# A recurrent cell whose two hand-overs between VectorE and ScalarE move to PSUM, with the background matmuls dealt out anew

### What does this kernel compute?

```python
# layer 0, conditioned: a1, b1, a2, b2 come from cond, rank 8
u = einsum('btd,bdr->btr', x, a2)
mid = gelu(einsum('btd,dl->btl', x, base_down) + einsum('btr,blr->btl', u, b2))
v = einsum('blr,btl->btr', b1, mid)
x1 = x + (x + einsum('btl,kl->btk', mid, base_up) + einsum('bkr,btr->btk', a1, v))
# layer 1: LSTM over 512 steps
xW = x1 @ Wx + b
for t in range(512):
    i, f, o, g = split(xW[:, t] + h @ Wh)      # sigmoid, sigmoid, sigmoid, tanh
    c = sigmoid(f) * c + sigmoid(i) * tanh(g)
    h = sigmoid(o) * tanh(c)
    out[:, t] = x1[:, t] + h
```

### What was edited?

The inputs of the gates go to the bank ps_ada[0], the tanh of the cell to the bank ps_turn, both in PSUM. The two banks held the rank products u and v and the table's x1; these now go to ps_flip (the bank ps_ada[1], where x and y are turned) and ps_mid (the bank ps_y, where mid is made), and three waits guard the sharing. The eighth step gets five table units where it had seven, the tenth to twelfth eight where they had seven, the last seven where it had eight.

```diff
-SLOT_SIZES = (6, 6, 6, 6, 8, 8, 8, 7, 7, 7, 7, 7, 7, 7, 7, 8)
+SLOT_SIZES = (6, 6, 6, 6, 8, 8, 8, 5, 7, 8, 8, 8, 7, 7, 7, 7)
...
         small = later(1)
-        inputs = [small[:, i * SLOT_W:i * SLOT_W + SLOT_W] for i in pair]
         prods = [small[:, 2 * SLOT_W + 2 * HG * i:2 * SLOT_W + 2 * HG * i + 2 * HG] for i in pair]
-        tanh_c = [small[:, 3 * SLOT_W + HG * i:3 * SLOT_W + HG * i + HG] for i in pair]
...
         ps_flip = ps_ada[1]
-        rank_x1_banks = ps_ada[0], ps_turn
+        tanh_c = [ps_turn[:, HG * i:HG * i + HG] for i in pair]
+        inputs = [ps_ada[0][:, i * SLOT_W:i * SLOT_W + SLOT_W] for i in pair]
+        rank_x1_banks = ps_flip, ps_mid
...
                     elif unit == "v":
                         if i == 0:
                             pe.wait_ge(prep_taken, m16 + TAKEN["mid"])
+                            if m16 > BT:
+                                pe.wait_ge(y_turned, m16 // BT - 1)
...
                 if n > 1:
                     pe.wait_ge(y_turned, n - 2)
+                    pe.wait_ge(prep_taken, (n - 1) * BT + TAKEN["v"])
...
                 pe.wait_ge(x_turned, min(n + 3, NB))
+                if n + 2 < NB:
+                    pe.wait_ge(prep_taken, (n + 2) * BT + TAKEN["u"])
```

### Where does the old version spend its time?

One profiled execution on the slowest core, in us unless ns is written; L12 is line 12 of the kernel. 1 busy time (PEld: TensorE's weight loads), 2 busy tenths in 40 slices (PEclk: granted clock), 3 DMA queues, 4 the chain that ended last, 5 costly groups with the idle time before them and its releaser, 6 DMA issues.

```text
span 2535.7 us, 168631 instructions
## 1 busy us (share of the span) xinstructions
PE 2354.6 (93%) x78753; PEld 2086.4 (82%) x78753; DVE 1879.4 (74%) x8102; ACT 563.3 (22%) x2178; POOL 36.7 (1%) x20
## 2 busy tenths in 40 slices
PE   4699999999999999999999999999999999999997
PEld 2388888888888888888888888888888888888886
DVE  2167777777777777777777777777777777777776
ACT  3112222222222222222222222222222222222221
POOL 3100000000000000000000000000000000000000
PEclk8899999999999999999999999999999999999999
DMA  9800000000000000000000000000000000000000
GB/s 378 347 9 13 13 6 11 13 13 13 13 12 5 13 13 13 13 13 10 8 13 13 13 13 13 8 10 13 13 13 13 12 6 12 13 13 13 9 8 7
DMA packets 30629, 72.88 MB, mean 29 GB/s; under 512 B 10756, under 2 KB 10976, under 8 KB 28904
## 3 DMA queue, kind: packets, MB, share of 16 engines
q1 hardware_dynamic: 25176, 51.18, 6.1%
q10 hardware_dynamic: 4496, 10.65, 1.1%
q0 software_dynamic: 256, 0.26, 0.0%
HBM read 53.67 MB, written 8.39 MB: 24 GB/s over the span
## 4 chain that ended last, share of the span: by engine, by line
PE 71%; DVE 23%; DMA 3%; issue 2%; SPq 0%; ACT 0%; DVEq 0%
PE ps_rec L518 57%; DVE xw L691 7%; PE ps_turn L442 5%; DVE w_sb L696 5%; PE ps_prep L442 5%; DMA w_sb<-in_L_cond_W_dram 3%; DVE w_sb L703 3%; DVE h_sb L718 3%; DVE gates L708 2%; DVE h_sb L713 2%; PE ps_y L442 2%; DVE h_sb L722 1%; PE ps_ada L442 1%; PE ps_ada L499 1%; PE ps_ada L492 1%
## 5 line engine op out<-in xcount | busy, mean ns | idle before, releaser
L518 PE MATMUL ps_rec<-wh_parts,h_sb 128*32 128x256 bf16 x49152 | 1461.3, 273 | 114.2 <-DVE h_sb L722 109.4
L518 PEld LDWEIGHTS ps_rec<-wh_parts,h_sb 128*32 128x32 bf16 x49152 | 1225.2, 97 | 336.1 <-DVE h_sb L722 278.7
L691 DVE STREAM_TRANSPOSE xw<-ps_rec 128x256 f32<-128x256 f32 x1024 | 469.0, 458 | 306.4 <-PE ps_rec L518 273.1
L358 ACT ACTIVATE gates<-w_sb 128x64 f32<-128x64 f32 x1024 | 263.3, 257 | 1348.5 <-DVE w_sb L696 1289.7
L442 PE MATMUL ps_prep<-pool_region,wx_sb 128*32 128x128 f32 x16384 | 497.1, 273 | 0.6 <-DVE pool_region L677 0.3
L442 PEld LDWEIGHTS ps_prep<-pool_region,wx_sb 128*32 128x32 f32 x16384 | 450.7, 110 | 2.2 <-DVE xw L685 0.9
L696 DVE TENSOR_REDUCE w_sb<-xw 128x64 f32<-128x256 f32 x1024 | 426.9, 417 | 17.6
L361 ACT ACTIVATE w_sb<-gates 128x16 f32<-128x16 f32 x1024 | 221.4, 216 | 515.9 <-DVE gates L708 515.9
L713 DVE SCALAR_TENSOR_TENSOR h_sb<-gates,w_sb 128x16 f32<-128x16 f32 x1024 | 197.9, 193 | 144.4 <-ACT w_sb L361 144.4
L718 DVE TENSOR_TENSOR h_sb<-h_sb 128x16 f32<-128x16 f32 x1024 | 197.1, 193 | 34.9
L722 DVE TENSOR_TENSOR h_sb<-h_sb 128x16 f32<-128x16 f32 x1024 | 190.6, 186 | 17.4
(11 more groups left out here) (90 smaller groups left out, 599.5 us busy)
## 6 DMA issues: line engine op xcount, KB each, us to landing
w_sb<-in_L_cond_W_dram SPq DMA_DIRECT2D x16, 2048.0 KB, 21.6
out_dram<-w_sb SPq DMA_DIRECT2D x256, 32.0 KB, 2.3
x_sb<-in_x_dram SPq DMA_DIRECT2D x248, 32.0 KB, 2.5
xw<-in_L_cond_Wh_dram ACTq DMA_DIRECT2D x4, 1024.0 KB, 11.2
wx_sb<-in_L_cond_Wx_dram ACTq DMA_DIRECT2D x4, 1024.0 KB, 12.2
pool_region<-in_L_cond_W_dram SPq DMA_DIRECT2D x1, 1024.0 KB, 6.8
wx_sb<-in_L_cond_base_up_dram ACTq DMA_DIRECT2D x1, 1024.0 KB, 19.6
down_sb<-in_L_cond_base_down_dram ACTq DMA_DIRECT2D x1, 1024.0 KB, 14.5
```

The lines of the kernel that those rows point to most:

```text
L358: nc.scalar.activation(gates[nh][:, 0:GATES * HG], inputs[nh], ACT.Tanh, scale=0.5).then_inc(gates_done[nh], 1)
L518: last = nc_mm(ps_rec[nh][GROUP * j:GROUP * j + GROUP, 0:GATES * HU], h_bits[:, c, :, 1], rhs[:, :, u0:u0 + HU], start=(first and w == 0), ...
L691: nc.vector.transpose(xw[par][:, nh, :, :, s:s + LEAD], ps_rec[nh][:, 0:GATES * HU]).then_inc(turn_done[nh], 1)
```

### What were the times without the change?

| | |
|---|---|
| median of 3 runs (lowest to highest) | 2539.84 us (2538.05 to 2545.3) |
| the profiled execution: its own time, its span | 2537.48 us, 2535.7 us |
| mean granted clock of TensorE | 0.99 |
| PE busy | 2354.6 us, 93% |
| DVE busy | 1879.4 us, 74% |
| ACT busy | 563.3 us, 22% |
| recurrent matmuls, L518 | busy 1461.3 us, idle before them 114.2 us |
| transposes out of ps_rec, L691 | busy 469.0 us, idle before them 306.4 us |

### What did the forecast say?

A 4.65 us step was seen as a loop between TensorE and the VectorE/ScalarE chain, both bounds close together. Hand-overs 17 us plus eighth step 6 us gave 23 us off 2539.8 us: 2517 us, between 2495 and 2548 us.

### Did it help?

New time over old: 0.9881, so faster.

The changed kernel takes 2508.68 us (median of 5 runs, 2507.87 to 2512.25) against 2541.8 us before (median of 5 runs, 2538.05 to 2545.3): a ratio of 0.9881, with an interval of 0.9869 to 0.9892. The forecast was 2517 us. The granted clock, as a mean over the 512 steps, was 1.00 in both kernels, so the clock has no part in the difference.

A forecast was written before the change was run, and what follows sets the result against it.

The forecast's parts named there:

- TensorE's last 24 products need the second half of h: In the loop between TensorE and VectorE/ScalarE, each step's last 24 TensorE products were said to wait for h's second half.
- About 39 ns less: ScalarE's tanh reading the gate inputs from PSUM: 584 ns against 623 ns from SBUF, once per step on the second-half chain.
- Some 20 ns: Guessed saving from ScalarE writing the tanh of the cell into PSUM; no row had a price.
- VectorE's write and read give about as much back: VectorE's PSUM write and read were guessed to cost about the 20 ns saved by ScalarE's write, leaving 0.04 us a step.
- Steps with eight matmuls keep only part of it: Steps with eight table matmuls, six of sixteen, have little TensorE slack; so 17 us instead of 20 us over 512 steps.
- It should fall to the ordinary 4.65 us: Eighth step, turning x and bound by TensorE at 4.84 us, loses two matmuls: 0.19 us in 30 blocks, 6 us.
- add waits that end long before they are reached: The moved PSUM banks' added waits were expected to end early; no time was counted for them.
- The way to the other side: VectorE's reduction write into PSUM costs 60 ns more, its tanh read 20 ns: about 2555 us; chance of slower 0.14.

### Why was the prediction right, and which of its terms were off?

**The cause.** The time fell, from 2541.8 to 2508.68 us, mostly because ScalarE's two tanh are shorter with one operand in PSUM. The one that reads its input there takes 224 ns instead of 257, the one that writes its output there 187 instead of 216, and both lie, for the second half of the hidden width, on the chain that closes the loop with TensorE. With both hand-overs put back in SBUF and all else of the change kept, the kernel took 2531.67 us against 2508.68 us, so 23 us of the 33 are theirs (22 us by the ratios to the kernel before, 0.9966 and 0.9881). They are nearly additive: with only the inputs of the gates in PSUM the kernel took 2521.94 us, 9.7 us less than with neither, with only the tanh of the cell there 2519.7 us, 12.0 us less. The rest goes with the new table, which alone brought the kernel before from 2541.18 to 2532.5 us. The granted clock, as a mean over the steps, was 1.00 in both kernels.

**"TensorE's last 24 products need the second half of h".** This was misread, though the sum does not use it. TensorE waits for the second half after 36 of the 96 products, so 60 stand behind that wait. The rest of the picture holds: before the change those 60 weight loads began at 1526.88 us, right behind the last subtraction of the second half (1526.64 us, 0.19 us long). A row of 96 loads took 2.57 us then, takes 2.54 us now and 2.52 us where nothing is waited for, so a still shorter chain of the second half alone would bring no more than some 0.02 us a step (an estimate from these rows).

**"About 39 ns less" for ScalarE's read**, from 584 against 623 ns at 512 elements: it measured 33 ns at 64 elements (257 to 224 ns). Right in kind and nearly in size, with some luck, as the 584 and 623 ns are of two different functions, a gelu and a scaling. From 512 down to 64 elements the saving stayed about the same.

**"Some 20 ns" for ScalarE's write**, a guess: it measured 29 ns. The Trainium skill, on the page "ScalarE: Activation LUTs", in the section on the steps of an ACTIVATE, says that ScalarE writes to PSUM faster than to SBUF; the trace agrees, with 187 against 216 ns.

**"VectorE's write and read give about as much back", some 20 ns.** This is the term that was most mis-sized. The reduction that writes PSUM grew by 8 ns, from 417 to 425, and the hidden state that reads PSUM fell by 9 ns, from 193 to 184: together nothing. The ordinary step shortened by about 56 ns (means of the ninth step of a block: 4.643 to 4.587 us) where 40 were forecast; the four durations alone add up to 63 ns less. The Trainium skill, on the page "Perfetto Trace Analysis", under "Optimizing Scalar/DVE Operations", gives an access overhead for VectorE of about 60 ns on SBUF and 125 ns on PSUM, and for ScalarE of about 93 and 51 ns. It calls these engine-busy times and puts the profiled latency at about twice that. For ScalarE the trace agrees roughly with the difference of 42 ns: 33 and 29 ns. For VectorE it does not agree with the difference of 65 ns: neither of the two moved accesses cost more than 8 ns in its duration, and nothing hides between the operations, as from the start of the second half's transpose to ScalarE's tanh of the gates, with VectorE's write between, it is 1.09 us before (1524.12 to 1525.21 us) and 1.10 us after (1483.34 to 1484.44 us). There the measurement decides.

**"Steps with eight matmuls keep only part of it", 17 us of the 20.** This missed as well. In the changed kernel steps with eight table units (the prediction's "matmuls") have the same median length as steps with seven, 4.59 us. TensorE's weight loads stood 0.31 us before h came in such a step before and stand 0.29 us now, of which 0.17 us are there even where TensorE waits for nothing. So the chain on VectorE still sets the length of these steps, and they keep the whole gain. What does keep its length is the second step of each block, which turns y: 4.64 us before and 4.63 us now. The weight loads behind it stand just those 0.17 us, so TensorE sets its length. The prediction did not count this step.

**"It should fall to the ordinary 4.65 us" for the eighth step, 6 us.** The mechanism was right: 4.85 us became 4.64 us with the new table alone and 4.59 us in the full change. With the old table put back under the new hand-overs the step is 4.85 us again, bound by TensorE. But the saving of 0.21 us (0.26 us with the new hand-overs) in 30 blocks, 6 to 8 us, does not all arrive in the profiled executions: from the first transpose of the first step to that of the last, the steps together got only 3.8 us shorter by the new table alone, and 3.1 us in the full change against the old table (2352.6 to 2349.4 us). The traces show where it goes: single steps that take 0.1 to 0.5 us longer than others of their place. They number 18 in the changed kernel, where they add up to some 4 us, and 10, 9, 12 and 4 in the four others with the new table (the table alone, both hand-overs in SBUF, only the inputs there, only the tanh there). With the old table they are 2 before the change and 4 with the new hand-overs, two of these in the eighth step. Each count is of one execution, and one kernel with the new table has no more than one with the old, so that the table brings them is likely and not shown. In 16 of the 18 in the changed kernel the weight loads stand still for a moment. Two such stops, each marked "issue", from the timeline of the changed kernel's weight loads:

```profile
1961.07 0.99 PEld L523 LDWEIGHTS ps_rec<-wh_parts,h_sb 128*32 128x32 bf16 x39 [0.31 <-issue]
1961.97 1.85 PEld L442 LDWEIGHTS ps_prep<-pool_region,wx_sb 128*32 128x32 f32 x64
1964.09 0.66 PEld L523 LDWEIGHTS ps_rec<-wh_parts,h_sb 128*32 128x32 bf16 x25 [0.27 <-DVE h_sb L727]
1965.09 1.86 PEld L523 LDWEIGHTS ps_rec<-wh_parts,h_sb 128*32 128x32 bf16 x71 [0.34 <-issue]
```

In the midst of the recurrent matmuls TensorE stands still for 0.3 us with nothing to wait for that the profile shows; elsewhere such stops also fall among the table's matmuls. Of the 18 late steps 14 are steps of eight or come right behind one. From the first stop shown to the second TensorE made 39, 64 and 25 loads, 128 in all, and in the seven traces all stops of this kind (0.18 us or more) that follow each other within 20 us lie a multiple of 128 loads apart, to within 5. The page of the changed kernel has a queue that moves instructions:

```profile
q8 instruction: 615, 10.08, 1.7%
```

These are 615 packets, 10.08 MB. TensorE ran 78753 loads and as many matmuls, so a packet would hold 256 of its instructions, or 128 pairs of load and matmul. If this queue is TensorE's, as the match of the numbers suggests, the stops keep step with the loading of its instructions. Whether a packet that comes late makes the stop was not tried and stays open.

**The moved banks "add waits that end long before they are reached".** Right: with the hand-overs back in SBUF and the new banks kept the kernel took 2531.67 us, against 2532.5 us with the old banks and the same table.

**The way to the other side**, VectorE's accesses 60 and 20 ns dearer and 2555 us: neither cost appeared.

**The sum.** Forecast were 17 us for the hand-overs and 6 for the table, 23 us off 2539.8 us. Measured were 33 us off 2541.8 us, 10 more, which puts the time 8 us below the forecast 2517 us. Of these 10, some 6 are from the hand-overs (23 against 17 us): VectorE gave nothing back, ScalarE's write saved 29 ns and not 20, and the steps with eight units kept their gain. The other 4 cannot be shared out: the median of the kernel with the new table alone fell by 8.7 us where its steps in the profiled execution fell by 3.8, single runs of one kernel spread over 2 to 8 us, and the beginning ahead of the steps differs by up to 5 us from trace to trace.

### What carries over to other kernels?

Where a small tile passes between VectorE and ScalarE on a chain of short dependent operations, each ScalarE operation with one operand in PSUM instead of SBUF saved about 30 ns here, whether it was the input or the output, and VectorE's side came out even. Read what such a saving is worth from the chain of one step, and look at how long the other engine still waits in the heaviest steps: where that wait is longer than the saving, these steps gain in full. Here 0.17 us of what the profile shows as idle ahead of TensorE's row of loads are there without any wait, so only what goes beyond them counts. A step that TensorE binds gains nothing from a shorter chain, and has to be relieved by moving its work to steps in which TensorE still waits.

### What did the runs show of the hardware that was not expected?

A VectorE operation with a PSUM operand was not dearer at these sizes: 425 against 417 ns for a reduction that writes 64 elements there, 184 against 193 ns for an operation that reads 16. TensorE showed stops of 0.18 to 0.61 us that no wait explains, in the middle of a row of 96 matmuls or of the table's, 23 in the 512 steps of the changed kernel and 2 in those of the kernel before, at a granted clock of 1.00 (the higher level, 2.4 GHz). Stops close to each other lay a multiple of 128 pairs of load and matmul apart, which is also what one of the 615 packets of the instruction queue would hold.
